# Weights loaded by converting DMA straight into their bf16 tiles, means subtracted in place, signals of token tiles on the operations

**Profile.** How to read it: one execution, slowest core, us unless ns; L and a number is a source line. 1 busy time by engine, 2 the same in 40 slices (tenths; PEclk the granted TensorE clock), 3 DMA queues, 4 the chain that set the end, 5 groups by cost and what they waited for, 6 DMA issues and landing times.

```text
span 1652.1 us, 39737 instructions; the slowest of 8 cores (1644.0 to 1652.1 us)
## 1 busy us (share of the span) xinstructions
PE 1524.6 (92%) x13316; PEld 1228.1 (74%) x13316; DVE 798.3 (48%) x1644; ACT 702.5 (43%) x1620; POOL 97.8 (6%) x180
## 2 busy tenths in 40 slices
PE   5887697899999999999999999999999999999984
PEld 2566576677788788888887887887888888888862
DVE  2578565537463544626354434535352625342433
ACT  3455644334444354434443433444443333343332
POOL 4111100000000000000000000000000000000000
PEclk9998898999999999999999999999999999999997
DMA  9767868355666484854855943992782476367510
GB/s 278 239 230 230 190 184 213 141 154 181 203 201 197 160 269 147 259 177 157 257 186 177 301 175 132 287 296 83 269 279 98 159 266 236 108 217 255 205 52 26
DMA packets 73826, 325.31 MB, mean 197 GB/s; under 512 B 9135, under 2 KB 9263, under 8 KB 51104
## 3 DMA queue, kind: packets, MB, share of 16 engines
q1 hardware_dynamic: 47840, 233.85, 42.6%
q0 software_dynamic: 25792, 88.91, 17.7%
HBM read 262.78 MB, written 58.20 MB: 194 GB/s over the span
## 4 chain that ended last, share of the span: by engine, by line
PE 77%; DVE 7%; DMA 6%; DVEq 4%; issue 3%; ACT 3%; ACTq 1%; POOL 0%; SPq 0%; POOLq 0%
PE psO L1389 24%; PE psS L1366 24%; PE psE L1533 6%; PE psE L1416 6%; PE psE L1473 6%; PE psE L1342 5%; DMA vscr<-s_xk 2%; DVE s_rinv L1101 2%; DMA s_xnT<-wkt 2%; PE psE L1315 1%; DMA kscr<-s_ks 1%; DMA s_xs<-xkv 1%; DVEq L1042 1%; DVE s_st_p L1039 1%; PE psE L1544 1%
## 5 line engine op out<-in xcount | busy, mean ns | idle before, releaser
L1366 PE MATMUL psS<-s_qp,s_ktile 128*128 128x256 bf16 (+1 forms) x4352 | 553.4, 272 | 19.0 <-ACT s_qp L813 11.0
L1389 PE MATMUL psO<-s_ptb,s_vtile 128*128 128x256 bf16 (+1 forms) x4352 | 557.0, 272 | 9.0 <-DVE s_ptb L1074 9.0
L1366 PEld LDWEIGHTS psS<-s_qp,s_ktile 128*128 128x128 bf16 x4352 | 414.1, 99 | 96.3 <-issue 24.8
L1389 PEld LDWEIGHTS psO<-s_ptb,s_vtile 128*128 128x128 bf16 x4352 | 419.6, 99 | 60.1 <-issue 10.4
L823 ACT ACTIVATE s_ptb<-psS,s_cst 128x256 bf16<-128x256 f32 (+1 forms) x544 | 253.9, 470 | 336.5 <-PE psS L1366 324.2
L1094 DVE TENSOR_TENSOR s_acc<-s_acc,s_ptb 128x256 f32<-128x256 f32 (+1 forms) x528 | 220.2, 417 | 245.2 <-ACT s_ptb L823 195.0
L1533 PE MATMUL psE<-s_bw,s_xnT 128*128 128x512 bf16 x488 | 117.0, 383 | 1.5 <-ACT s_xnT L911 1.5
L1140 DVE SCALAR_TENSOR_TENSOR s_av<-psE,s_sc_a,s_cbc 128x512 f32<-128x512 f32 x60 | 45.1, 751 | 149.0 <-PE psE L1473 148.4
L1473 PE MATMUL psE<-s_wfc,s_hT 128*128 128x512 bf16 x480 | 113.4, 379 | 2.1 <-DVE s_cbc L1026 2.1
L1416 PE MATMUL psE<-s_yb,s_wv 128*128 128x256 bf16 x960 | 114.6, 273 | 0.0
L1416 PEld LDWEIGHTS psE<-s_yb,s_wv 128*128 128x128 bf16 x960 | 93.9, 98 | 10.9
(11 more groups left out here) (257 smaller groups left out, 1246.6 us busy)
## 6 DMA issues: line engine op xcount, KB each, us to landing
s_ktile<-kscr SPq DMA_DIRECT2D x84, 1024.0 KB, 6.7
s_vtile<-vscr SPq DMA_DIRECT2D x84, 1024.0 KB, 10.1
s_xs<-xkv POOLq DMA_DIRECT2D x52, 512.0 KB, 8.3
s_xb<-xq POOLq DMA_DIRECT2D x32, 512.0 KB, 8.0
out<-s_xb POOLq DMA_DIRECT2D x32, 512.0 KB, 4.4
vscr<-s_xk SPq DMA_DIRECT2D x48, 256.0 KB, 8.1
kscr<-s_ks SPq DMA_DIRECT2D x48, 256.0 KB, 7.0
yscr<-s_xh SPq DMA_DIRECT2D x15, 512.0 KB, 2.7
```

The source lines that it names most:

```text
L1366: mm = e.matmul(out=bank_of(b)[:, lo:256], lhsT=ktile[:, ko:ko + 128], rhs=qp[:, qo + lo:qo + GQ], start=c == 0, stop=c == NCH - 1)
L1389: mm = e.matmul(out=psO[:, c * GQ + lo:(c + 1) * GQ], lhsT=vtile[:, vo:vo + 128], rhs=pt_ap(m, lo), start=ms == 0 and c % 2 == 0, stop=las ...
```

**Timings so far.**

| | us |
|---|---|
| median of 3 runs | 1659.08 (1653.16 to 1707.2) |
| the profiled execution, its own time | 1653.9 |
| its span, slowest of 8 cores | 1652.1 (fastest core 1644.0) |
| TensorE busy (matmul) | 1524.6, 92% of the span |
| VectorE busy | 798.3, 48% |
| ScalarE busy | 702.5, 43% |
| GpSimd busy | 97.8, 6% |
| DMA, over the span | 325.31 MB, 197 GB/s |

**Task.**

```python
def attn(x, Wq, Wk, Wv, Wfc, bfc, gamma, beta):
    q, k, v = x @ Wq, x @ Wk, x @ Wv
    att = softmax(where(causal, q @ k.T / 32, -inf))
    out = layer_norm(att @ v + v, gamma, beta)
    return out @ Wfc + bfc

def ffn(x, base_W, base_b, shared_A, shared_B, routed_A, routed_B, router_W, router_b):
    base = x @ base_W.T + base_b
    shared = (x @ shared_A.T) @ shared_B.T
    gate = softmax(x @ router_W.T + router_b)        # top 2 of 6, renormalised
    routed = sum_e sparse_w[e] * ((x @ routed_A[e].T) @ routed_B[e].T)
    return base + shared + routed

x = x + layernorm(attn(layernorm(x), ...))
x = x + layernorm(ffn(layernorm(x), ...))
```

**Patch.** The chunks of Wq and Wk go straight from fp32 in HBM to bf16 in their tiles by a converting DMA that GpSimd issues, 16 loads at the head of its queue, followed by four token tiles, the small constants and four more token tiles. The conversion stage pc on ScalarE and VectorE is gone, and the product A0 waits for the loads themselves. Wv, Wfc and base_W come as two converting loads of four chunks (2 MB of fp32) each, and the low-rank matrix lb as one, issued behind the pb of tiles 2, 4, 7, 9, 12, 14 and 15. Stages ws and wd keep their places but read and write the bf16 tile in place; for Wfc a drain stands between its two VectorE operations, where the second overwrites what the first reads. The eight staging slots hold token tiles alone. The signal that a token tile is normalised is put on the normalising operation itself, where a drain and a separate empty instruction gave it before; the same goes for a finished weight chunk. The signal of a transposed tile was a drain and a small ScalarE operation; its readers now wait for the release of the PSUM bank by the copy.

```diff
@@ -126,8 +126,7 @@
 
 
 
-    items = [(k, c) for c in range(NCH) for k in ("wq", "wk")]
-    items += [("x", t) for t in range(4)]
+    items = [("x", t) for t in range(4)]
     for g in range(NG):
         if g == EPI_FROM:
             early = len(items)
@@ -135,8 +134,6 @@
             for st, _, n in entry:
                 if st == "pa":
                     items.append(("x", n))
-                elif st == "ws":
-                    items.append(WCH[n])
     slots, before, prev = [], [], []
     for n in range(len(items)):
         slots.append(n % XEARLY if n < early else (n - early) % XS)
@@ -146,6 +143,12 @@
     return items, early, slots, before, prev
 
 
+
+
+WLOADS = {2: ("wv", 0), 4: ("wv", 4), 7: ("wf", 0), 9: ("wf", 4),
+          12: ("bw", 0), 14: ("bw", 4), 15: ("lb", 0)}
+WSEM = {wl: n for n, wl in enumerate(WLOADS.values())}
+
 ITEMS, NEARLY, XSLOT, XUSE, XPREV = staging()
 NTH = {it: n for n, it in enumerate(ITEMS)}
 
@@ -153,8 +156,6 @@
 def schedule():
 
     out = []
-    for c in range(2 * NCH):
-        out.append(("pc", 0, c))
     out.append(("A0", 0, 0))
     xe = x_entries(list(range(4)))
     for k in range(8):
...
@@ -516,6 +514,16 @@
                         SQ: sq[:].bitcast(F32), SA: av[:],
                         SX: xnT[:].bitcast(F32)}[b]
             return xs[:, b * D:(b + 1) * D]
+
+        def xs_last(b):
+
+            last = max(n for n in range(NEARLY) if XSLOT[n] == b)
+            return ITEMS[last][1] + 1
+
+        def k_made(e, t):
+
+            b = eb(("pt", 0, t))[1]
+            e.wait_ge(free[b], after(("pt", 0, t), b))
 
         def staged(n):
 
@@ -584,7 +592,7 @@
                                     in_=xk[:, ring]).then_inc(
                                         vst_out[ms % 2], 16)
                     elif stage == "pt" and sbk >= NDIR:
-                        e.wait_ge(ks_rdy, ms + 1)
+                        k_made(e, ms)
                         e.dma_start(out=kscr[sbk][:, cols],
                                     in_=ks[:, ring]).then_inc(
                                         kst_out[ms % 2], 16)
...
@@ -661,28 +671,43 @@
 
             @block.gpsimd
             def _(e):
-                srcs = {"wq": "wqt", "wk": "wkt", "wv": "wv", "wf": "wfc",
-                        "bw": "basewt", "x": "xkv"}
-
                 def load(n):
-                    kind, c = ITEMS[n]
                     if XUSE[n]:
-                        e.wait_ge(xs_free[XSLOT[n]], XUSE[n])
+
+                        e.wait_ge(xk_rdy, ITEMS[XPREV[n]][1] + 1)
+                    e.dma_start(out=xs_ap(n),
+                                in_=dr["xkv"][ITEMS[n][1]]).then_inc(
+                                    xs_in[XSLOT[n]], 16)
+
+                def load_weights(kind, c):
+                    done = w_in[WSEM[kind, c]]
                     if kind == "lb":
-                        e.dma_start(out=xs_ap(n)[0:NH, :],
-                                    in_=dr["lb"]).then_inc(
-                                        xs_in[XSLOT[n]], 16)
-                    else:
-                        e.dma_start(out=xs_ap(n),
-                                    in_=dr[srcs[kind]][c]).then_inc(
-                                        xs_in[XSLOT[n]], 16)
+                        e.dma_start(out=lb[0:NH, :], in_=dr["lb"]).then_inc(
+                            done, 16)
+                        return
+                    if kind != "wv":
+
+                        e.wait_ge(free["S1"], after(("A1", 0, 7), "S1"))
+                    dst, src = {"wv": (wv, "wv"), "wf": (wfc, "wfc"),
+                                "bw": (bw, "basewt")}[kind]
+                    e.dma_start(
+                        out=dst[:, c * D:(c + 4) * D].rearrange(
+                            "p (c d) -> p c d", c=4),
+                        in_=dr[src][c:c + 4].rearrange("c p d -> p c d"),
+                    ).then_inc(done, 16)
 
                 def load_behind(m):
 
                     if m in XPREV:
                         load(XPREV.index(m))
 
-                for n in range(XEARLY):
+                for c in range(NCH):
+
+                    e.dma_start(out=bw[:, c * D:(c + 1) * D],
+                                in_=dr["wqt"][c]).then_inc(wqk_in[c], 16)
+                    e.dma_start(out=wfc[:, c * D:(c + 1) * D],
+                                in_=dr["wkt"][c]).then_inc(wqk_in[c], 16)
+                for n in range(4):
                     load(n)
                 e.wait_ge(con, 1)
                 e.dma_start(out=cbc[0:1, :], in_=dr["bfc"]).then_inc(
@@ -696,14 +721,15 @@
                              (rb12[:], dr["rb12"])):
                     e.dma_start(out=o, in_=i).then_inc(small_in, 16)
 
+                for n in range(4, XEARLY):
+                    load(n)
+
                 for tag in ORDER:
                     stage, g, ms = tag
-                    if stage == "pc":
-                        load_behind(ms)
-                    elif stage == "wd":
-                        load_behind(NTH[WCH[ms]])
-                    elif stage == "pb":
+                    if stage == "pb":
                         load_behind(NTH["x", ms])
+                        if ms in WLOADS:
+                            load_weights(*WLOADS[ms])
                     elif stage in ("h0", "H"):
                         for qb in range(2):
                             n = 2 * g + qb
@@ -726,19 +752,7 @@
                 e.wait_ge(con, 1)
                 for tag in ORDER:
                     stage, g, ms = tag
-                    if stage == "pc":
-                        kind, c = ITEMS[ms]
-                        if kind == "wq":
-                            e.wait_ge(xs_in[XSLOT[ms]], staged(ms))
-                            e.activation(out=bw[:, c * D:(c + 1) * D],
-                                         in_=xs_ap(ms),
-                                         func=AF.Copy).then_inc(
-                                             xs_free[XSLOT[ms]], 1)
-                            e.drain()
-                            e.activation(out=sc_a[0:1, 30:31],
-                                         in_=cst[0:1, 0:1],
-                                         func=AF.Copy).then_inc(wq_rdy, 1)
-                    elif stage == "A0":
+                    if stage == "A0":
                         for k in range(0, 8, 2):
                             b = BANKS[k]
                             e.wait_ge(full[b], filled(tag, b))
@@ -754,21 +768,17 @@
                             in_=bank_of(b), func=AF.Copy).then_inc(free[b], 1)
                     elif stage == "ws":
                         kind, c = WCH[ms]
-                        n = NTH[kind, c]
-                        e.wait_ge(xs_in[XSLOT[n]], staged(n))
+                        if c % 4 == 0:
+                            e.wait_ge(w_in[WSEM[kind, c]], 16)
                         np_ = NH if kind == "lb" else 128
                         if ms >= 4:
 
                             e.wait_ge(wgt_rdy, ms - 3)
                         dst = {"wv": wv, "wf": wfc, "bw": bw, "lb": lb}[kind]
-                        if kind in ("wf", "bw") and c == 0:
-
-                            e.wait_ge(free["S1"],
-                                      after(("A1", 0, 7), "S1"))
+                        w = dst[0:np_, c * D:(c + 1) * D]
                         sm = wst[0:np_, 4 + ms % 4:5 + ms % 4]
                         e.drain()
-                        e.activation(out=dst[0:np_, c * D:(c + 1) * D],
-                                     in_=xs_ap(n)[0:np_], func=AF.Copy,
+                        e.activation(out=w, in_=w, func=AF.Copy,
                                      accum_out=sm)
                         e.drain()
                         e.activation(out=wst[0:np_, ms % 4:ms % 4 + 1],
@@ -800,9 +810,6 @@
                         e.activation(out=dst,
                                      in_=bank.bitcast(BF16),
                                      func=AF.Copy).then_inc(free[b], 1)
-                        e.drain()
-                        e.activation(out=sc_a[0:1, 30:31], in_=cst[0:1, 0:1],
-                                     func=AF.Copy).then_inc(ks_rdy, 1)
                     elif stage == "q":
                         bank, b = eb(tag)
                         e.wait_ge(full[b], filled(tag, b))
...
@@ -965,16 +972,7 @@
                 e.engine_nop().then_inc(con, 1)
                 for tag in ORDER:
                     stage, g, ms = tag
-                    if stage == "pc":
-                        kind, c = ITEMS[ms]
-                        if kind == "wk":
-                            e.wait_ge(xs_in[XSLOT[ms]], staged(ms))
-                            e.tensor_copy(out=wfc[:, c * D:(c + 1) * D],
-                                          in_=xs_ap(ms)).then_inc(
-                                              xs_free[XSLOT[ms]], 1)
-                            e.drain()
```

(53 more changed lines are left out.)

**Effect.** New time over old: 0.9961, so close to no change.

The changed kernel takes 1652.12 us (median of 12 runs) against 1660.92 us of the kernel before (12 runs); the ratio is 0.9961, with a 95% interval from 0.9945 to 0.9976. That is 0.39% faster, some 6.5 us, where 22 us were forecast. Runs in which the cores of one die show a lower granted clock are left out of every ratio and interval, while the medians take them in and so lie up to 2.7 us too high, and where a trace caught such a run (both edits together, further down) its four other cores are read.

A forecast was written before the change was run, and what follows sets the result against it. TensorE was taken to bound the kernel nearly everywhere, with gains where it waits in the first 210 us; 4, 11, 4 and 3 us made 22 us, from 1659 to about 1637 us, range 1614 to 1658.

The forecast's parts named there:

- 4 in the first stretch: First 50 us, products of Wq and Wk: dropping a conversion and a staging slot's turnaround per chunk saves 4 us.
- 11 off the transposes' waits from 82 to 210 us: Transposes waiting for normalised tiles: a third of their 34.2 us of waits over the first 290 us goes, 11 us.
- 4 of clock: In the first 210 us: granted clock of 0.93, 0.91 and 0.88 partly won back as TensorE's gaps close, 4 us.
- 3 behind 400 us: Behind 400 us, where TensorE has 22.5 us idle: 3 us saved.
- The rival, converting DMAs at half the rate: Wq and Wk loads hold the first stretch 31 us longer, other weights crowd the stores: about 1690 us; chance of slower 0.05.
- the mechanism: From 82 to 210 us: fewer drains and nops, bf16 mean subtraction, no ScalarE signal, and deeper token prefetch shorten transposes' waits.
- the third taken off all 34.2 us of the transposes' waits: Transposes' 14 waits for normalised tiles over the first 290 us: a third of 34.2 us saved, 11 us.

The follow-up runs named there:

- both edits together: Changed kernel with tile 31's statistics moved away from its load in group 5 and loads of tiles 20 to 22 held back: 1638.11 us, ratio 0.9843.

**Why the prediction was wrong: the gain came, and was given back behind it.**

The forecast was 22 us: 4 in the first stretch, 11 off the transposes' waits from 82 to 210 us, 4 of clock, 3 behind 400 us. Measured were 0.39% (0.24 to 0.55%), about 6.5 us. The main cause is that the change is worth 10.1 us to the end of group 2 (143.7 us against 153.8) and that groups 3, 4 and 5 then take 2.2, 3.3 and 5.4 us longer than before, in group 3 at a ring of stores onto which loads had moved and in group 5 at a load that is used at once (group 4 stays open); a second trace of the changed kernel shows 1.6, 4.1 and 4.4. The traces show where the gain went, but too much of its loss: in them 0.8 us is left at the end of the last group (1586.9 us against 1587.7), in the times 6.5 us; the two traced executions of the changed kernel (1656.69 and 1656.73 us) were slower than its medians and that of the kernel before (1653.9 us) was faster than its own.

1. **The first stretch, 4 us: right in size, and in part by luck.** The forecast counted a conversion and a staging slot's turnaround for each chunk. Group 0 ends 4.6 us earlier; 2.9 of them remain with the old signals put back. The waits of the product of Wq and Wk hardly shrank on the core that the forecast read (17.6 us before, 16.8 after), because they are for the loads. What went there is one wait of 4.8 us at the first refilled slots, and the matmuls at the lower clock behind it: from 20 to 30 us the granted clock was 0.77 before and 1.00 after. The slot was in the forecast, the clock of this stretch was not. The rival, converting DMAs at half the rate, did not come: the 16 chunks were in and multiplied at 34 us, where it had taken 38.

2. **From group 1 to the end of group 2: the mechanism was right.** These two groups shrink by 5.8 us (30.9 and 40.6 to 29.0 and 36.7). The transposes' waits for tiles 0 to 15 fell by a third, as forecast: from 17.0 to 11.1 us on one core, from 17.1 to 10.7 on another. With the old signals put back, the kernel loses 4.6 of the 10.1 us at the end of group 2, so drains and empty instructions behind VectorE's tiles, with ScalarE's small operation behind a transposed tile, are worth nearly as much as all of the loading. The granted clock from 82 to 154 us rose from 0.91 to 0.95 on one core; no run prices the forecast's 4 us of clock by itself.

3. **The step that failed: the third taken off all 34.2 us of the transposes' waits.** About half of these waits (17.1 us on the core that was read) belongs to tiles from 16 on, which go through a two-deep ring of stores. On that core the whole sum fell by 9.4 us, close to the 11 us counted, but that was this core's luck: on another it rose from 26.6 to 29.0 us, and in group 3 the median of the eight cores rose from 6.2 to 9.1. The forecast said itself that the change leaves that ring alone, and yet took its third there too; and it looked at the weights that left this stretch, not at what would move into it. With the weights loaded earlier, the loads of tiles 20 to 22 and of two residual tiles, 2.5 MB, no longer queue behind the weights of group 3 (194 us and later on one core) but start at 156 us, on top of the stores that the ring waits for. The stores landed in 10.5 and 9.7 us (median, on one core) in place of 5.8 and 4.6, the transposes waited 10.6 us on that core in place of 4.9, and the group took 56.4 us in place of 54.2. Two runs show the cause. With the loads held back until the weights were done, the stores landed in 3.3 and 2.9 us and group 3 took 49.2 us in place of 56.4; with buffers of their own for the last two tiles, so that nothing waited for the slow stores, it took 48.8. Either brings the kernel to 1648 us, 0.9944 and 0.9952 of the kernel before; the intervals (0.9925 to 0.9962 and 0.9939 to 0.9966) overlap that of the change itself, so that the 7 us rest on the traces.

   The Trainium skill has the rule in "DMA: Bandwidth & Descriptors", section "Issuing engines are not separate DMA queues": transfers started by different engines run on the same 16 DMA engines and interleave. The trace agrees: beside loads issued by GpSimd the stores issued by SyncE landed in 10.5 us, without them in 3.3.

4. **The other step that failed: nothing was counted between 290 and 400 us.** In group 5 a token tile is loaded into the slot that a tile has just left, and VectorE takes its statistics almost at once. On one core VectorE waited 8.5 us for that load in place of 4.0, ScalarE 7.8 us behind it, TensorE 4.2 us behind that, and from 315 to 345 us the granted clock fell to 0.77 (0.89 before). With the preparation of group 5 spread out, so that the load starts 20.8 us earlier and the statistics stand well behind it, the clock there is 1.00, group 5 takes 75.3 us in place of 86.2, and the kernel 1644.33 us where the unaltered change took 1655.15 beside it; the intervals overlap, and in the traces the last group ends 9.5 us earlier. With this and the loads of group 3 held back together, the kernel took 1638.11 us, 0.9843 (0.9757 to 0.9930), and the last group ended 14.6 us earlier. So the lost gain was not held by the sum of the transfers, which was the strongest rival; in that case the last group would have ended no earlier.

5. **Behind 400 us, 3 us: about half.** From the end of group 6 to that of group 15 it is 1144.0 us before and 1142.5 after.

What stays open: why the load in group 5 takes longer than before the change, and why group 4 takes 3 to 5 us more (80.3 to 82.4 against 77.0) in every run with the new loading. In group 4 VectorE's and ScalarE's waits for the rings of stores grew from 7.4 and 7.7 to 11.3 and 9.7 us on one core (from 203 to 281 us; after the change):

```profile
DVE s_xk L1052 <- DMA vscr<-s_xk: 11.3, 2, 7.5
...
ACT s_ks L810 <- DMA kscr<-s_ks: 9.7, 1, 9.7
```

No run took these waits alone away. Cores that reach such a place closer together may slow one another: at the end of group 2 the eight lie 6.3 us apart before and 1.8 after. The traces of group 5 fit this. Before, the eight cores issued the load over 7.6 us, and VectorE waited 4.0 to 5.4 us for it; after, six cores issued it within 2.2 us of one another and waited 8.1 to 8.8 us, and the two that came 4.8 and 8.5 us behind them waited 6.9 and 6.0. With buffers of their own for two tiles of group 3, two cores came 9.9 and 3.1 us ahead of the rest and waited 5.4 and 5.8 us, the rest 8.0 to 9.1. With the old signals put back, where group 5 took 81.0 us, the cores came over 13.0 us and waited 4.0 to 6.8, so that run does not show that the signals as such lengthen the load. No run set the cores apart on purpose, and the cause is not shown.

**What to carry to other kernels.**

A transfer that is moved away from one place lets the next one in its queue start earlier: look up what now starts there, and whether somebody waits for a short store or load beside it. Time gained ahead of a stretch that is held by a ring or by a just-in-time load counts only when that ring or load is slack; follow the gain group by group through the trace, on more than one core, before adding it to the end. A load into a slot that has just come free, whose data the next operation in an engine's list uses, holds up everything that the list has behind it: here 8.5 us on VectorE, 7.8 on ScalarE and 4.2 on TensorE.

**What the runs showed of the hardware.**

Subtracting the mean in place from bf16 took 478 ns for 128 x 1024, from fp32 746 ns. The lines by form, core 1, from 60 to 300 us (count, busy us, mean ns), before:

```profile
L1010 DVE TENSOR_SCALAR s_wv<-s_xs,s_wst 128x1024 bf16<-128x1024 f32 x3 | 2.2, 746 | 0.0
```

and after:

```profile
L1009 DVE TENSOR_SCALAR s_wv<-s_wv,s_wst 128x1024 bf16<-128x1024 bf16 x8 | 3.8, 478 | 0.4 <-ACT s_wst L784 0.4
```

The Trainium skill says in "VectorE: DVE Perf Modes", section "What auto-detection actually checks", that a one-source operation between SBUF tiles takes its fastest mode where every tensor is 16-bit too, and a slower one where not. The trace agrees: a factor of 1.6. ScalarE's copy with its row sum took 1.06 us from either.

The 16 converting loads of Wq and Wk (512 KB of fp32 read, 256 KB of bf16 written by each) were in and multiplied at 33 to 34 us on the eight cores; plain loads of the same fp32 bytes, with the conversion on ScalarE and VectorE, at 38 to 40 us.

In group 3 the loads of 512 KB (2.5 MB per core) and the stores of 256 KB (2 MB per core) took 10 to 16 us each to land where they ran together, and 3 to 6 us each where they started 25 us apart (medians, core 1). The DMA share was 1.01 from 156 to 176 us on that core while only 180 GB/s were moved,

```profile
156.00:176.00 20.00, 10.51 (x80) 8.29 (x80) 6.94 (x16) 6.47 (x11) 2.66 (x5) 0.70 1.01 180
```

against 0.93 and 273 GB/s in the first 50 us of the kernel before on core 5, so a share near one does not say that bytes move at their fastest.
